# One-hots as pairs, 128 columns wide, in a two-layer GNN kernel on one core

### Which function is being tuned?

```python
agg = segment_sum(h[src], dst, num_segments=n)        # a sum over the edges into each node
# block 0: two SAGE layers, then log_softmax
h = relu(concat([h, agg * inv_deg]) @ W1 + b1)
h = concat([h, segment_sum(h[src], dst) * inv_deg]) @ W2 + b2
x = x + log_softmax(h)
# block 1: two SAGE convolutions with means, then two linear layers
h = relu(mean_agg(h) @ Wl0.T + bl0 + h @ Wr0.T)
h = relu(mean_agg(h) @ Wl1.T + bl1 + h @ Wr1.T)
x = x + relu(h @ Wa.T + ba) @ Wb.T + bb
```

### What does the change do?

The one-hots of a group lay as [2 kinds, 125 values, 4 windows], so each window's one-hot had its elements four apart. Now they lie as [2 kinds x 2 pairs, 128 values, 2 windows]: elements two apart, and 128 values in place of 125, so that the stationary operand has 128 columns and 128 rows of PSUM are written. The comparison covers 1024 elements in place of 1000, with innermost runs of two in place of four. For that the keys are stored group by group (four of `kp`, four of `kn`), the keys of the last chunk apart from them (`kr`), by four small copies at the start in place of one. In the last chunk a group covers 256 elements, two apart, in place of 250, four apart. The moving operand still has 125 columns.

```diff
-        iota = sb("iota", P * GW, F16)
+        iota = sb("iota", 128 * 2, F16)
+        kr = sb("kr", 2 * S, F16)
...
+        kn = lay(NWIN, F16)
...
-        kpn = over(hs_b, up, 2 * NWIN, F16)
-        kp, kn = kpn[:, 0:NWIN], kpn[:, NWIN:]
-        keys = kpn.rearrange("p (k n) -> p k n", k=2)
-        by_window = lambda t: t.rearrange("p (v w) -> p v w", w=GW)
-        onehots = [over(hs_b, up + 2560 + 2048 * i, 2 * P * GW, F16).rearrange("p (k v w) -> p k v w", k=2, w=GW)
+        NG = NWIN // GW
+        quads = over(hs_b, up, NG * 2 * GW, F16)
+        keys = quads.rearrange("p (q w) -> p q w", w=2)
+        quad = quads.rearrange("p (g k w) -> p g k w", k=2, w=GW)
+        rest = kr.rearrange("p (k n) -> p k n", k=2)
+        onehots = [over(hs_b, up + 2560 + 2048 * i, 2 * 128 * GW, F16).rearrange("p (q v w) -> p q v w", q=4, w=2)
                    for i in range(4)]
-        iota4 = by_window(iota)
+        iota2 = iota.rearrange("p (v w) -> p v w", w=2)
...
-                nw = GW if full else 1
-                win = g * GW if full else NFULL * S * GW + (g - NFULL * S)
-                shape = [128, 2, P, nw]
-                last = nc.vector.tensor_tensor(onehots[slot][:, :, :, 0:nw], iota4[:, :, 0:nw].unsqueeze(1).to_broadcast(shape),
-                                               keys[:, :, ds(win, nw)].unsqueeze(2).to_broadcast(shape), ALU.is_equal)
+                if full:
+                    shape = [128, 4, 128, 2]
+                    last = nc.vector.tensor_tensor(onehots[slot], iota2.unsqueeze(1).to_broadcast(shape),
+                                                   keys[:, ds(g * 4, 4), :].unsqueeze(2).to_broadcast(shape), ALU.is_equal)
+                else:
+                    shape = [128, 2, 128, 1]
+                    last = nc.vector.tensor_tensor(onehots[slot][:, 0:4:2, :, 0:1], iota2[:, :, 0:1].unsqueeze(1).to_broadcast(shape),
+                                                   rest[:, :, ds(g - NFULL * S, 1)].unsqueeze(2).to_broadcast(shape), ALU.is_equal)
                 last.then_inc(sem("onehot"), 1)
...
                 for w in range(GW if c_full else 1):
-                    last = nc.tensor.matmul(bank(i % 2 if b is None else b)[0:P, w * WD * S:(w + 1) * WD * S], onehots[slot][:, 0, :, w],
-                                            onehots[slot][:, 1, :, w], start=True, stop=True)
+                    last = nc.tensor.matmul(bank(i % 2 if b is None else b)[:, w * WD * S:(w + 1) * WD * S], onehots[slot][:, w // 2, :, w % 2],
+                                            onehots[slot][:, 2 + w // 2, 0:WD * S, w % 2], start=True, stop=True)
...
-            nc.gpsimd.iota(iota4, [[1, P], [0, GW]], base=0, channel_multiplier=0,
+            nc.gpsimd.iota(iota2, [[1, 128], [0, 2]], base=0, channel_multiplier=0,
...
-            nc.vector.tensor_copy(kp[:, :], kp_i).then_inc(sem("split"), 1)
+            by_quad = lambda t: t[:, 0:NG * GW].rearrange("p (g w) -> p g w", w=GW)
+            nc.vector.tensor_copy(quad[:, :, 1, :], by_quad(kn)).then_inc(sem("split"), 1)
+            nc.vector.tensor_copy(rest[:, 1, :], kn[:, NFULL * S * GW:NWIN]).then_inc(sem("split"), 1)
+            nc.vector.tensor_copy(quad[:, :, 0, :], by_quad(kp_i)).then_inc(sem("split"), 1)
+            nc.vector.tensor_copy(rest[:, 0, :], kp_i[:, NFULL * S * GW:NWIN]).then_inc(sem("split"), 1)
...
-            dve.wait_ge(sem("split"), 1)
+            dve.wait_ge(sem("split"), 4)
```

### Where does the old version spend its time?

The page is one execution under the profiler, slowest core; times in us unless marked ns, Lnnn a source line. Parts: engine busy times, 40 slices in busy tenths (PEclk is TensorE's granted clock), DMA queues, the critical chain, the costliest instruction groups (busy, mean ns, idle before and its releaser), DMA issues.

```text
span 636.5 us, 9707 instructions
## 1 busy us (share of the span) xinstructions
PE 591.3 (93%) x3133; PEld 348.6 (55%) x3133; DVE 243.6 (38%) x483; ACT 219.3 (34%) x391; POOL 28.7 (5%) x35
## 2 busy tenths in 40 slices
PE   0348999999999999999999999999999999999996
PEld 0336786868677656444545545654454545444455
DVE  5569885858576751476741111110010101000000
ACT  0466665656565542254542212211111111011112
POOL 2810000000000000001110000000000000000000
PEclk9999999999999999999999999999999999999999
DMA  9303000100000000432311000030020100101011
GB/s 228 91 11 93 0 17 2 33 1 32 0 32 16 18 20 23 129 97 88 82 33 42 16 16 16 5 91 16 1 49 0 44 5 18 31 6 42 0 37 27
DMA packets 28303, 23.97 MB, mean 38 GB/s; under 512 B 4783, under 2 KB 27618, under 8 KB 28149
## 3 DMA queue, kind: packets, MB, share of 16 engines
q1 hardware_dynamic: 23740, 20.49, 12.3%
q10 hardware_dynamic: 3337, 1.80, 1.4%
q0 software_dynamic: 1200, 1.33, 0.7%
HBM read 17.41 MB, written 6.19 MB: 37 GB/s over the span
## 4 chain that ended last, share of the span: by engine, by line
PE 89%; DMA 3%; POOL 2%; DVE 2%; issue 1%; ACT 1%; ACTq 0%; SPq 0%; DVEq 0%; POOLq 0%
PE ps L818 51%; PE ps L835 22%; PE ps L853 12%; PE ps L828 2%; DMA key_d<-adj 1%; POOL adj L1146 1%; PE ps L1039 1%; POOL adj L1158 1%; POOL adj L1152 1%; DMA invc<-inv_d 1%; DMA wt_d<-adj 1%; DMA adj<-key_d,adj 1%; PE ps L1011 1%; PE ps L1357 1%; DMA adj<-in_dst_dram 0%
## 5 line engine op out<-in xcount | busy, mean ns | idle before, releaser
L818 PE MATMUL ps<-adj,hs_b 125*128 (+2 forms) x1050 | 205.7, 352 | 0.0
L818 PE MATMUL ps<-adj,hs_a 125*128 (+2 forms) x700 | 162.4, 357 | 0.0
L818 PEld LDWEIGHTS ps<-adj,hs_b 125*128 125x128 f16 x1050 | 95.6, 97 | 105.8 <-issue 9.9
L475 DVE TENSOR_TENSOR hs_b<-iota,hs_b 128x1000 f16<-128x1000 f16 (+1 forms) x175 | 130.2, 797 | 40.5 <-PE ps L853 34.8
L680 ACT ACTIVATE adj<-ps 125x500 f32 (+3 forms) x175 | 98.2, 567 | 52.3 <-PE ps L853 47.5
L853 PEld LDWEIGHTS ps<-hs_b 128*125 128x125 f16 x625 | 94.9, 204 | 35.5 <-DVE hs_b L475 9.9
L853 PE MATMUL ps<-hs_b 128*125 128x125 f16 x625 | 103.6, 298 | 4.6 <-ACT adj L680 2.3
L818 PEld LDWEIGHTS ps<-adj,hs_a 125*128 125x128 f16 x700 | 69.8, 107 | 37.0 <-issue 5.0
L665 DVE TENSOR_TENSOR hs_a<-ps,hs_a 125x512 f32<-125x512 f32 (+1 forms) x7 | 4.4, 634 | 170.3 <-PE ps L1085 170.3
L835 PE MATMUL ps<-aggT,wts 128*128 128x500 f32 (+1 forms) x112 | 44.5, 540 | 0.4 <-ACT aggT L778 0.4
L835 PE MATMUL ps<-aggT,hs_a 128*128 128x500 f32 (+1 forms) x84 | 35.1, 540 | 0.5 <-ACT aggT L806 0.5
(11 more groups left out here) (143 smaller groups left out, 341.3 us busy)
## 6 DMA issues: line engine op xcount, KB each, us to landing
invc<-inv_d SPq DMA_DIRECT2D x24, 250.0 KB, 3.4
self_d<-hs_b SPq DMA_DIRECT2D x6, 250.0 KB, 2.0
hs_b<-self_d SPq DMA_DIRECT2D x6, 250.0 KB, 3.5
hs_b<-in_x_dram SPq DMA_DIRECT2D x6, 250.0 KB
x_d<-hs_b SPq DMA_DIRECT2D x6, 250.0 KB
hs_a<-x_d SPq DMA_DIRECT2D x6, 250.0 KB
out_dram<-hs_a SPq DMA_DIRECT2D x6, 250.0 KB
wt_d<-adj SPq DMA_DIRECT2D x1, 1152.0 KB, 4.1
```

Source lines behind the costliest of these rows:

```text
L475: last = nc.vector.tensor_tensor(onehots[slot][:, :, :, 0:nw], iota4[:, :, 0:nw].unsqueeze(1).to_broadcast(shape), keys[:, :, ds(win, nw)] ...
L818: last = nc.tensor.matmul(acc[:, 0:n], hs[:, ds(s * (2 * w) + part * w + h * 128, 128)], adj[0:P, ds(s * N + c * C, n)], start=(isinstance ...
```

### What were the times without the change?

| | |
|---|---|
| median of 3 runs | 639.3 us (638.74 to 639.43) |
| profiled execution | 638.31 us, span 636.5 us, mean granted clock 0.998 |
| TensorE matmuls (PE) | busy 591.3 us, 93% |
| TensorE weight loads (PEld) | busy 348.6 us, 55% |
| VectorE (DVE) | busy 243.6 us, 38% |
| ScalarE (ACT) | busy 219.3 us, 34% |
| GpSimd (POOL) | busy 28.7 us, 5% |

### What was predicted before the run?

TensorE was taken to bound the overlapped chunks, VectorE next: 17 us off in five full chunks, 1.4 off in the partial one, 3.5 lost at the start, about 15 us off, likeliest 625 us, range 608 to 646.

### Did it help?

The kernel now needs 4.6% less time.

The kernel takes 609.72 us (609.24 to 610.18) after the change and 639.24 us before it, 29.5 us less: ratio 0.9539, 95% interval 0.9523 to 0.9556. The profiled execution after took 610.18 us, its span is 608.4 us; the one before took 638.31 us, with a span of 636.5 us.

The account below looks back on a forecast made before the run.

Parts of the forecast that it names:

- The limit: Building the next chunk's adjacency: TensorE limits at 0.89 us a group, 0.45 for four counting matmuls, 0.44 for two aggregation matmuls.
- Counting at 0.055 us: Counting matmuls on TensorE: each falls from about 0.11 to 0.055 us with 128 stationary columns, a group to 0.67 us.
- another matmul with 128 contiguous stationary columns: The matmul with 128 contiguous f16 stationary and 125 moving columns, one every 0.055 us, taken as the pace for counting.
- VectorE as the next limit: One-hots in overlapped chunks: one every 0.86 us, so VectorE needs 23.6 us a chunk against 27, saving five times 3.4.
- the 127 ns: One-hot on VectorE: 805 ns taken against 678 estimated, the excess put down to 250 runs of four, 0.5 ns each.
- the 23.6 us a chunk on VectorE: VectorE's work for a full chunk after the change: 21.5 us of one-hots and 2.1 us of other work.
- a stretch of 27 us: The profiled stretch with TensorE busy throughout, VectorE 17.88 us and ScalarE 15.56 us, used as the time of a chunk.
- The start: The VectorE-bound first chunk: slower one-hots cost 25 x 0.14 = 3.5 us.
- The last chunk: The partial chunk: faster counting on TensorE gives back 1.4 us.
- The prediction's side case: One-hots on VectorE: if runs cost nothing extra, the kernel takes about 612 us.
- The rival in which a run costs the same whatever its length: One-hots of 512 runs take about 1.5 us, VectorE 37 us a chunk, kernel near 700 us; slower in all 0.33.

### Why was the prediction wrong?

The main cause of the measured 29.5 us: the elements of a one-hot lie two apart in place of four, so that TensorE streams the moving operand of a counting matmul twice as fast. A kernel with 128 values, the keys stored by group and the elements still four apart took 636.5 us and 0.44 us for four counting matmuls; with the moving operand alone read two apart (it then takes in other elements, in instructions of the same sizes) it took 612.8 us and 0.23 us. From 639.8 us with the width alone, the keys by group bring 3.3 us, the moving operand 23.7, and what is left of the change 3.1, down to 609.7 us.

**The limit.** The prediction put TensorE's share in the overlapped chunks at the front, with 0.89 us a group, and that was right: all the gain but 1.7 us lies between the first aggregation and the last count, where 26.5 us of 165.1 went, and a full chunk fell from 30.05 to 24.97 us.

**Counting at 0.055 us: right in size, wrong in reason.** It argued from another matmul with 128 contiguous stationary columns that the width would bring this pace; 0.23/4 = 0.058 us came. But that matmul's moving operand was contiguous too, and this was overlooked. That the size came out was luck: the width alone, with elements four apart, left the kernel at 639.8 us, and elements two apart with only 125 columns took it to 611.6 us. In the kernel before, two limits lay close together: moving columns four apart held a matmul at 0.11 us (also where the load was short), and the stationary operand of 125 columns four apart (203 ns a load, overlapping) at 0.10 us (where the moving one was two apart). Freeing the moving operand alone in the kernel before therefore gave only 633.1 us, shortening the load alone nothing. Elements two apart cure both at once, a width of 128 only the load. The Trainium skill, page "TensorE: Matmul & The Clock Gate", section "Weight-path perf modes — Fast Weight Load (FWL) and DoubleRow", has the fast load switched on at 128 weights of a type other than FP32. This trace agrees as to the load (203 to 116 ns by the width alone), and shows that it bought no time as long as the moving operand was slower.

**VectorE as the next limit: the step that failed.** The prediction read the 127 ns by which a one-hot exceeded its estimate as 0.5 ns for each of 250 runs of four, expected 946 ns for 512 runs of two, and so cut the gain of a chunk from about 5.5 to 3.4 us. The one-hot took 686 ns, one every 0.60 us, less than TensorE's 0.66 us a group. Runs of four with the keys stored group by group took 688 ns, with the old order 821 ns: the place of the keys had cost that time, and the change moved them. Whether it is their distance (a group's two rows of keys start 8 bytes apart in place of 1250) or their alignment (1250 is no multiple of four) was not tried. So the 23.6 us a chunk on VectorE did not come: in 27 us, more than a whole chunk after the change, VectorE was busy 17.63 us.

The same step had a second fault. It set the 23.6 us for 25 groups against a stretch of 27 us, but that stretch held only 22 groups; a chunk before took 30.05 us. Against this, 23.6 us leave room for 6.4 us, more than the 5.5 us that TensorE was to give back, so the cut to 3.4 us did not follow even at 946 ns. What a one-hot of 946 ns would have cost in waits, with four buffers, no run shows.

At 0.23 us less for each of 25 groups a chunk would take 24.3 us; 24.8 to 25.3 us came. Three of these chunks have 0.3 to 0.4 us in which TensorE stands idle for a one-hot or for the copy of the counts; the rest is not traced to a cause.

**The start.** For the first chunk, which VectorE paces, 3.5 us more were forecast. From the first count to the first aggregation it took 17.75 us in place of 20.57, 2.8 us less, since the one-hots became quicker; the first count itself came 1.1 us later, which leaves 1.7. Storing the keys by group alone was worth 3.3 us in a kernel whose counting stayed slow.

**The last chunk.** 1.4 us were forecast, from counting alone, and 2.05 us came (22.68 to 20.63 us), mostly from VectorE: its one-hots of one window are quicker two elements apart (446 ns) than four apart (747 to 775 ns, whatever the order of the keys). With counting as fast as after the change and these one-hots still at 769 ns, the last chunk took 22.3 us.

**The sum.** The 15 us forecast were 17 in the full chunks, 1.4 in the last and a loss of 3.5 at the start; about 24.5, 2.05 and 1.7 us came, 28.1 us in the spans. The prediction's side case, in which runs of two cost a one-hot nothing extra, gave about 612 us: it named this outcome and was not taken as the likeliest. The rival in which a run costs the same whatever its length (about 700 us) did not come either: its sign, 747 ns for 250 runs of one element, fell to 446 ns for 256 such runs once the elements lay two apart.

### What carries over to other kernels?

Look at the step of both matmul operands: with f16 elements four apart, 125 moving columns took 0.11 us, two apart 0.058 us, and a shorter weight load bought nothing until the moving side was freed. Before a pace is taken from another matmul, compare both of its operands, the moving one too. When an elementwise operation takes longer than its element count tells, vary the place of each operand before the excess is put down to one feature of its shape. And set the work of a chunk against the length of a whole chunk: 25 groups took 30.05 us here, not the 27 us of the stretch that was read.

### What did the runs show of the hardware?

- TensorE streamed f16 columns 8 bytes apart at about half the pace of columns 4 bytes apart (0.11 against 0.058 us for 125). The Trainium skill, page "SBUF — State Buffer", section "Door 1: The DMA port swizzle", has accesses to the same 16-byte line at full bandwidth and lets bf16, also of two bytes, be strided eight elements for free. The measurement differs here, for TensorE's moving operand, and decides. VectorE's one-hots of one window differ likewise (446 ns two apart, 747 to 775 ns four apart), though there the iota was read at the new step too and the keys lay elsewhere, so the distance was not tried alone.
- 125 stationary columns two apart were loaded in 141 ns, fast enough for 0.24 us a group; 125 columns four apart took 203 ns, 128 four apart 113 to 116 ns, 128 two apart 98 to 106 ns.
- The first groups of the overlapped stretch took 1.25 to 1.29 us both before and after, though the granted clock on record there was 1.00 (2.4 GHz) in the trace of before and 0.50 (1.2 GHz) in that of after. Two aggregation matmuls took 0.82 to 0.83 us in these groups of both kernels, 0.43 to 0.44 later. Counting four apart took 0.47 us there and 0.45 later, two apart 0.42 and 0.23: where TensorE's other work went at half pace, counting four apart hardly slowed. Why the trace of before has 1.00 there is open.
